# Values of fourteen batches of the second cross-attention projected while experts are chosen and kept in HBM; its transposes one half step later

## What was changed

Values of batches 2 to 15 are no longer projected inside the second cross-attention. While experts are chosen and tokens scattered, TensorE multiplies the unrounded context by the value weights (four plain matmuls of 256 columns in a batch, in place of twelve of rounded parts), ScalarE copies the result out of PSUM, and it is stored in HBM, 256 KB a batch; the context for this is loaded anew, 256 KB a batch. In the attention a transfer brings the values of a batch back. Transposes follow three half steps behind scores (before: two), weighing of values two half steps later than before; VectorE combines one half step later and drains outputs at even half steps instead of odd ones. Some semaphores elsewhere are merged, with the same order of work.

```diff
+VT = 4
+EARLY = 2
+STORED = (B - EARLY) // 2 * 16
+V_AT = (EARLY + 1, EARLY + 2)
...
     b, n = divmod(j, 2 * C)
-    item = {1: (b + 1, 0), 2: (b + 1, 1), 3: (b, "v")}.get(n)
+    item = {1: (b + 1, 0), 2: (b + 1, 1)}.get(n)
...
+        vx = at("vx", 16, [P, VT, C, SK])
+        v_made = at("v_made", 28, [P, 2, 2, D])
...
+        v_parts = nc.dram_tensor("v_parts", (B, P, 2 * D), F32, kind="Internal").ap()
...
+            def load_value_context(b):
+
+                sl = (b - EARLY) % VT
+                sp.dma_start(vx[:, sl], a["ctxT"][b].rearrange("p (c n) -> p c n", c=C)).then_inc(s_vx[sl], 16)
+
+            def load_values(b):
+
+                sp.wait_ge(s_vmove[b % 2], STORED)
+                sp.wait_ge(st["l1x"]["pv_done"], C * (b - 1))
+                sp.dma_start(vs[:, b % 2].rearrange("p h d -> p (h d)"), v_parts[b]).then_inc(s_vmove[b % 2], 16)
...
-                    sp.wait_ge(st["l1x"]["kv_filled"], kv_order(2)[b - CT, "v"] + 1)
+                    sp.wait_ge(st["l1x"]["kv_filled"], kv_order(2)[b - CT, 1] + 1)
...
             sp.dma_start(W["l1x"][:, 0:6], a["w_l1x"].rearrange("p (w c d) -> p w c d", w=6, c=C)).then_inc(s_w[1], 16)
+            sp.wait_ge(s_zero, ZERO)
+            for b in range(EARLY, EARLY + VT):
+                load_value_context(b)
             sp.wait_ge(s_w_free, 3)
             sp.dma_start(W["l1a"][:, 0], a["w_l1a"].rearrange("p (c d) -> p c d", c=C)).then_inc(s_w[0], 16)
-            sp.wait_ge(s_scat, 16 * TOP * TILES)
-            load_tokens(0)
-            load_tokens(1)
+            for b in range(EARLY, B):
+                if b == B - 2:
+                    sp.wait_ge(s_scat, 16 * TOP * TILES)
+                    load_tokens(0)
+                    load_tokens(1)
+                sp.wait_ge(s_vmade, b - EARLY + 1)
+                sp.dma_start(v_parts[b], v_made[:, b % 2].rearrange("p h d -> p (h d)")).then_inc(s_vmove[b % 2], 16)
+                if b + VT < B:
+                    load_value_context(b + VT)
...
-            for b in range(CT, B):
-                load_split(b)
-            sp.wait_ge(st["l1x"]["kv_filled"], B * 3)
+            for b in range(EARLY, B):
+                if b + 1 < B:
+                    load_split(b + 1)
+                load_values(b)
+            sp.wait_ge(st["l1x"]["kv_filled"], 2 * B + EARLY)
...
                 def values(u):
                     spread_inverse(s, u)
                     pe.wait_ge(s["pt_drained"], 2 * u + 2)
-                    pe.wait_ge(s["kv_drained"], order[u // C, "v"] + 1)
+                    if u // C < EARLY:
+                        pe.wait_ge(s["kv_drained"], order[u // C, "v"] + 1)
+                    else:
+                        pe.wait_ge(s_vmove[u // C % 2], STORED + (u // C - EARLY) // 2 * 16 + 16)
                     weigh_values(s, u)
 
-                for j in range(2 * UNITS + 4):
+                for j in range(2 * UNITS + 6):
                     if j < 2 * UNITS:
                         scores(j)
                     for b, item in kv_half(j):
                         project_kv(b, item)
-                    if 0 <= j - 2 < 2 * UNITS:
-                        transposes(j - 2)
-                    if j % 2 == 0 and j >= 4:
-                        values(j // 2 - 2)
+                    if 0 <= j - 3 < 2 * UNITS:
+                        transposes(j - 3)
+                    if j % 2 == 0 and 0 <= j // 2 - 3 < UNITS:
+                        values(j // 2 - 3)
...
+            def project_values(batches):
+
+                for b in batches:
+                    sl = (b - EARLY) % VT
+                    pe.wait_ge(s_vx[sl], ((b - EARLY) // VT + 1) * 16)
+                    bank = ringA.to_fill(pe)
+                    for part in range(2):
+                        for c in range(C):
+                            i = pe.matmul(ps[:, bank, part * D:(part + 1) * D], vx[:, sl, c, part * P:(part + 1) * P],
+                                          W["l1x"][:, 3, c, :], start=(c == 0), stop=(c == C - 1))
+                    i.then_inc(s_fa, 1)
+
+            wait_weights("l1x")
+            project_values(range(EARLY, V_AT[0]))
             pe.wait_ge(s_sel, 1)
             bank = ringD.to_fill(pe)
             pe.matmul(ps[:, bank, 0:TILES * E], k("earlier"), rt[:, 0, :], start=True, stop=True)
             pe.matmul(ps[:, bank, TILES * E:2 * TILES * E], k("all"), rt[:, 0, :], start=True, stop=True).then_inc(s_fd, 1)
 
+            project_values(range(V_AT[0], V_AT[1]))
             pe.wait_ge(s_gw, 1)
             for h in range(2):
                 bank = ringA.to_fill(pe)
@@ -923,7 +973,9 @@
                 i = pe.matmul(ps[:, bank, t % 2 * D:(t % 2 + 1) * D], gwT[:, t * P:(t + 1) * P], bb2[:], start=True, stop=True)
                 if t % 2:
                     i.then_inc(s_fd, 1)
+            project_values(range(V_AT[1], B))
             pe.wait_ge(s_dd, ringD.fills)
+            pe.wait_ge(s_da, ringA.fills)
...
-                for j in range(2 * UNITS + 3):
+                for j in range(2 * UNITS + 4):
                     if j == 2 * UNITS + 2:
                         deviation_rms(slice(0, 6))
-                    if j >= 3:
-                        evac(j - 3)
+                    if j >= 4:
...
+            def drain_early_values(batches):
+
+                for b in batches:
+                    bank = ringA.to_drain(act)
+                    wge(act, s_vmove[b % 2], (b - EARLY) // 2 * 16)
+                    act.activation(v_made[:, b % 2].rearrange("p h d -> p (h d)"), ps[:, bank, :], ACT.Copy).then_inc(s_da, 1)
+                    act.wait_ge(s_da, ringA.drains)
+                    act.sem_inc(s_vmade, 1)
+
             act.wait_ge(s_router, 1)
             act.activation(router[:, 1], router[:, 0], ACT.Exp).then_inc(s_router, 1)
+            drain_early_values(range(EARLY, V_AT[1]))
             for h in range(2):
                 bank = ringA.to_drain(act)
                 act.activation(gwT[:, h * BANK:(h + 1) * BANK], ps[0:E, bank, :], ACT.Copy).then_inc(s_da, 1)
@@ -1409,7 +1471,9 @@
                 act.sem_inc(s_gwT, 1)
             for q in range(1, 3):
                 for n in range(CH):
+                    drain_early_values(range(V_AT[1] + 2 * q - 2 + n, V_AT[1] + 2 * q - 1 + n))
                     round_weights(0, q, n)
+            drain_early_values(range(V_AT[1] + 4, B))
...
-                for j in range(2 * UNITS + 4):
+                for j in range(2 * UNITS + 7):
                     if j < 2 * UNITS:
                         maxes(j)
                     if 0 <= j - 1 < 2 * UNITS:
                         sums_inverse(j - 1)
-                    out, new = (j - 5) // 2, (j - 3) // 2
+                    out, new, drained = (j - 7) // 2, (j - 3) // 2, (j - 8) // 2
                     if j % 2 and 0 <= out < UNITS:
                         copy_inverse(s, out)
-                    if j % 2 and 0 <= out < UNITS:
                         scale_values(s, out)
                     if j % 2 and 0 <= new < UNITS:
                         dve.wait_ge(s["sums_ready"], 2 * new + 2)
                         widen_inverse(s, new, ri[:, new % 4, :].rearrange("p (r m) -> p r m", m=2)[:, :, 0])
-                    if j % 2 and 0 <= out < UNITS:
-                        extract_even(s, out, None)
-                    if 0 <= j - 1 < 2 * UNITS:
-                        combine(j - 1)
-                    if j % 2 and 0 <= out < UNITS:
-                        extract_odd(s, out)
+                    if j % 2 == 0 and 0 <= drained < UNITS:
+                        extract_even(s, drained, None)
+                    if 0 <= j - 2 < 2 * UNITS:
+                        combine(j - 2)
+                    if j % 2 == 0 and 0 <= drained < UNITS:
+                        extract_odd(s, drained)
```

More of the change, by code:

```diff
@@ L135, in kv_order @@
             order += kv_half(j)
-    assert len(order) == B * (maps + 1)
+    assert len(order) == (2 * B if maps == 1 else 2 * B + EARLY)
     return {item: n for n, item in enumerate(order)}
@@ L273, in build @@
         ident = k("ident")
-        s_in = {n: sem("in_" + n) for n in ("x0", "x1", "con", "vec", "rows_mask", "router")}
+        s_in = {n: sem("in_" + n) for n in ("x0", "x1", "con_vec", "rows_mask", "router")}
         s_w = [sem(f"weights_in_{i}") for i in range(2)]
@@ L300, in build @@
             st[n] = {m: sem(f"{n}_{m}") for m in (
-                "qk_ready", "s_done", "mx_ready", "exp_done", "pt_filled", "pt_drained",
-                "pv_done", "o_drained", "kv_drained", "ri_ready") + (() if n == "l0x" else ("p_ready",))
-                + (("kv_filled", "even_ready", "sums_ready", "r_copied", "o_scaled", "w_split") if n in ("l0x", "l1x") else ("km_ready", "max_ready", "sum_ready", "proj_filled", "proj_drained"))
+                "s_done", "mx_ready", "exp_done", "pt_filled", "pt_drained",
+                "pv_done", "o_drained", "kv_drained", "ri_ready") + (() if n == "l0x" else ("p_ready", "qk_ready"))
```

(35 more changed lines are left out.)

## The program it belongs to

```python
attn1 = softmax(einsum('bhqd,bhkd->bhqk', q1, k1) * SCALE)
attn2 = softmax(einsum('bhqd,bhkd->bhqk', q2, k2) * SCALE)
diff_attn = attn1 - (lambda_1 - lambda_2 + LAMBDA_INIT) * attn2
x = einsum('bhqk,bhkd->bhqd', diff_attn, v1)      # v1 = ctx @ kv1_w[D:].T, 16 heads of 16
x = rms_norm(x) * norm_w @ proj_w.T + proj_b
```

## Baseline

| | |
|---|---|
| time, median of 3 runs | 1012.97 us (1010.83 to 1013.58) |
| the profiled execution: time, span | 1009.64 us, 1007.8 us |
| TensorE busy | 844.3 us, 84% |
| VectorE busy | 766.0 us, 76% |
| ScalarE busy | 590.2 us, 59% |
| mean granted TensorE clock | 0.912 |
| 345 to 360 us (tokens scattered): TensorE busy, granted clock | 0.00 us, 0.50 |
| 744 to 809 us (five batches of the second cross-attention): TensorE, VectorE, ScalarE busy | 63.35, 52.41, 56.61 us of 65 |

### Profiler output for the unedited kernel

The page is one execution under the profiler, slowest core; times in us unless marked ns, Lnnn a source line. Parts: engine busy times, 40 slices in busy tenths (PEclk is TensorE's granted clock), DMA queues, the critical chain, the costliest instruction groups (busy, mean ns, idle before and its releaser), DMA issues.

```text
span 1007.8 us, 20130 instructions
## 1 busy us (share of the span) xinstructions
PE 844.3 (84%) x7412; PEld 701.0 (70%) x7412; DVE 766.0 (76%) x1774; ACT 590.2 (59%) x1475; POOL 144.2 (14%) x218
## 2 busy tenths in 40 slices
PE   7899998777886349999998177999999987588997
PEld 5688885454565239999998134777777766468786
DVE  4789886895595728888885757788888869699994
ACT  4688883743554226777773135888888865134423
POOL 0000001040040420000004400111111100034324
PEclk9999999977998559999999775999999977899998
DMA  7353210302300145666633203011111030000000
GB/s 256 127 205 110 97 44 5 123 2 101 131 3 11 42 156 200 220 214 240 239 141 106 73 0 126 22 43 44 42 26 42 22 126 1 0 1 1 1 17 26
DMA packets 33815, 85.26 MB, mean 85 GB/s; under 512 B 5817, under 2 KB 15553, under 8 KB 29249
## 3 DMA queue, kind: packets, MB, share of 16 engines
q1 hardware_dynamic: 28112, 75.99, 21.2%
q0 software_dynamic: 1536, 4.20, 1.3%
q10 hardware_dynamic: 4080, 3.93, 1.1%
HBM read 62.61 MB, written 19.40 MB: 81 GB/s over the span
## 4 chain that ended last, share of the span: by engine, by line
PE 56%; DVE 26%; ACT 9%; issue 4%; POOL 3%; DMA 2%; SPq 0%; ACTq 0%; DVEq 0%; POOLq 0%
PE ps L606 20%; PE ps L966 8%; PE ps L636 7%; PE ps L642 5%; PE ps L585 4%; ACT e L1250 3%; DVE big_b L2129 3%; PE ps L650 3%; DVE big_b L2130 2%; DVE mx L1701 2%; DVE big_b L2120 2%; DVE big_b L2134 2%; POOL moe_in L2181 2%; PE ps L796 2%; DVE self_max L1773 1%
## 5 line engine op out<-in xcount | busy, mean ns | idle before, releaser
L1250 ACT ACTIVATE e<-ps,mx 128x256 f32<-128x256 f32 x256 | 119.5, 482 | 38.0 <-DVE mx L1701 37.9
L636 PE MATMUL ps<-kts,QM 32*128 32x256 f32 x768 | 94.8, 416 | 10.2 <-ACT e L1250 5.1
L1701 DVE TENSOR_REDUCE mx<-ps 128x4 f32<-128x1024 f32 x64 | 78.3, 1224 | 27.1 <-PE ps L636 26.3
L636 PEld LDWEIGHTS ps<-kts,QM 32*128 32x128 f32 x768 | 57.3, 191 | 30.5 <-issue 18.5
L1989 DVE TENSOR_TENSOR w_lo<-big_a,w_hi 128x1024 fp32r<-128x1024 f32 x60 | 73.0, 1223 | 4.0 <-ACT w_hi L1396 3.9
L1427 ACT ACTIVATE gact<-ps,bb1s 128x256 f32<-128x256 f32 x120 | 50.4, 471 | 39.4 <-PE ps L606 22.5
L1396 ACT ACTIVATE w_hi<-big_a 128x1024 fp32r<-128x1024 f32 x60 | 63.2, 1060 | 16.0 <-PE ps L966 15.7
L606 PE MATMUL ps<-xb_hi,w_hi 128*128 128x256 f32 x240 | 69.5, 289 | 3.0 <-DVE xb_lo L1972 1.6
L606 PE MATMUL ps<-xb_lo,w_hi 128*128 128x256 f32 x240 | 68.0, 283 | 0.0
L606 PE MATMUL ps<-xb_hi,w_lo 128*128 128x256 f32 x240 | 68.0, 283 | 0.0
L966 PE MATMUL ps<-w_hi,h_hi 128*128 128x256 f32 x240 | 67.2, 280 | 0.3 <-DVE h_lo L1982 0.3
(11 more groups left out here) (243 smaller groups left out, 2550.0 us busy)
## 6 DMA issues: line engine op xcount, KB each, us to landing
big_a<-in_we SPq DMA_DIRECT2D x30, 1024.0 KB, 6.5
ctxs<-in_ctxT SPq DMA_DIRECT2D x16, 256.0 KB, 3.5
ctx_parts<-ctx_hi SPq DMA_DIRECT2D x16, 256.0 KB, 2.0
ctx_parts<-ctx_lo SPq DMA_DIRECT2D x16, 256.0 KB, 2.5
ctx_hi<-ctx_parts SPq DMA_DIRECT2D x16, 256.0 KB, 2.7
ctx_lo<-ctx_parts SPq DMA_DIRECT2D x16, 256.0 KB, 3.0
moe_in<-big_b SPq DMA_DIRECT2D x5, 768.0 KB, 4.7
xs<-moe_in SPq DMA_DIRECT2D x15, 256.0 KB, 5.2
```

The costliest lines, as they stand in the source:

```text
L636: return pe.matmul(ps[:, bank, half * SK:(half + 1) * SK], QM[32 * r:32 * r + 32, mp, g, b * 2 * S:(b + 1) * 2 * S], kts[32 * r:32 * r + 3 ...
L1250: i = act.activation((e1, e2)[mp][:, u % 4, r * SK:(r + 1) * SK], ps[:, r, mp * SK:(mp + 1) * SK], ACT.Exp, bias=mx[:, u % 4, n:n + 1], ac ...
L1701: dve.tensor_reduce(mx[:, u % 4, 4 * hp:4 * hp + 4], ps[:, 2 * hp:2 * hp + 2, :].rearrange("p r (m n) -> p (r m) n", m=2), X_AXIS, ALU.max ...
```

## Timing with the edit

Run time went up by 1.5%.

The changed kernel takes 1026.74 us (1022.03 to 1027.76, 4 runs) where the kernel before takes 1011.9 us beside it: a ratio of 1.0152, with a 95% interval of 1.0105 to 1.0199. It is slower by about 15 us. The profiled execution has a span of 1026.0 us (before: 1007.8 us), 18.2 us more.

A forecast was written before the change was run, and what follows sets the result against it. TensorE was taken to set the pace where the change gains. Ten batches at 1.5 us and four at about 1.0 us gave 19 us; the end cost 3 less 2 us, moved work zero: 1013 - 18 = 995 us, between 982 and 1006.

The forecast's parts named there:

- The fall of the clock: Second cross-attention: TensorE with less to do gets half its clock, 3.2 us more for 14 batches, 1058 us; slower: 0.06.
- the wait: Second cross-attention: transposes three half steps behind scores find input ready, removing 1.35 us from 12.56 us, leaving 11.21 us.
- the forecast 11.5 us: Batch time in the second cross-attention: 11.21 us plus a little given back by the scores, maxima and exponentials ring.
- the first half of this step: Second cross-attention: without value projection, a 13.01 us batch takes 12.56 us, as batch 1 did in the old loop.
- The moved work: Value matmuls, stores and loads where TensorE idles until 368.89 us, 14 times four matmuls; counted as zero.
- crowding: Before the experts: stores and loads of moved values may crowd the scatter, so experts begin up to 4 us later.
- a warmer clock: Experts' first 48 matmuls: moved work may lift the clock, bringing 7.92 us down towards 5.7 us, a gain of 2 us.
- The end of the loop: End of second cross-attention: last values two half steps later, 3 us more; last value projection gone, 2 us less.

## Review

### Why the kernel became slower, and the prediction wrong

The forecast was 995 us, faster by 18 us, with 0.06 for a slower kernel; measured was 1026.7 us, slower by 1.5%.

**The main cause is TensorE's clock.** With the value projections out of the loop of the second cross-attention, TensorE waits 1.19 us in every batch for VectorE, and three times in the loop, just behind that wait, its granted clock falls from 1.0 (2.4 GHz) to 0.5 (1.2 GHz) for about 13 us. A batch then takes 17.3 us in place of 12.4 us, and each episode costs 6.0 us, 18 us in all; at the end of the loop another stretch at 0.60 follows (before: 0.79). What shows it is a kernel that differs only in four useless matmuls per batch (of the identity, their result read by nobody) put into that wait: from 640 to 810 us its clock stayed at 1.0, its batches took 12.39 us, and the whole took 0.9974 of the kernel before (interval 0.9941 to 1.0006) where the changed one took 1.0152. The Trainium skill describes this kind of loss on its page "TensorE: Matmul & The Clock Gate", section "A second HAM failure mode: psum-queue depth-cycling": in another kernel, one in bf16, short idle times that come again and again between groups of matmuls make the clock swing between its two levels. The trace here agrees: it swings between 1.0 and 0.5 in a loop whose longest single wait for VectorE is 1.2 us.

**The fall of the clock was named, and priced as unlikely.** The forecast had it as its strongest case against, at 1058 us, and set it aside because one batch of the kernel before, which projects no values either, had kept the full rate. One batch was no evidence for fourteen: the changed kernel also kept the rate behind its first such wait, at 641.6 us, and lost it behind the second, at 654.0 us. The price was off as well: it put all 14 batches at half clock, 3.2 us each, while the clock came back each time and three batches paid most, about 17.3 us in place of 12.4 us.

**The step that failed first was the wait.** The forecast took 1.35 us off a batch of 12.56 us, because transposes three half steps behind scores were to find their input ready. But the change moves VectorE's combination by one half step too. When TensorE comes to the transposes of half step j - 3, behind the scores of j, their combination still stands in VectorE's queue behind the maxima of j - 1, whose scores TensorE has only just finished, and the transposes still wait, 1.19 us. A batch at the full rate therefore took 12.39 us, not the forecast 11.5 us, and the gain there was 0.62 us a batch, not 1.5 us. With early values and the old order a batch took 12.55 us, as batch 1 of the kernel before had: the first half of this step held, and the new order took off 0.16 us more, where some 1.06 us had been forecast. With the combination put ahead of the maxima the wait went, and the kernel took 0.9966 of before; a batch then took 12.04 us, since two other waits opened, 0.53 us for ScalarE to drain projected keys and 0.25 us for the exponentials of the half step two before. So even with the wait away, the forecast 11.5 us was not reached.

**Taking out the projection and reordering are different things.** Early values with the old order took 1.0152 of before, with the clock falling as in the whole change. The new order with values projected in the loop took 0.9970, with the clock at 1.0 and 12.62 us a batch in place of 13.01 us. So it was the removed work that had kept TensorE fed in the old loop.

**The moved work was counted as free, and costs 4 us.** The forecast allowed up to 4 us for crowding and set 2 us of a warmer clock against it. In the changed kernel the experts' first matmuls begin 4.3 us later, and 48 of them take 7.44 us where they took 7.92 us: 0.5 us back, not 2. The reason is a chain of its own, not the scatter, which was done only 0.8 us later: 38% of the 40.1 us ahead of the experts' first matmuls are matmuls of values, 18% their stores (3.6 us each, two buffers), 10% context loads (4.0 us). Added to the old kernel without any use of the result, the moved work cost 0.36% (0.13% to 0.59%).

**The end of the loop.** The forecast had 3 us more for later values and 2 us less for the last projection. The stretch from the second half step of the last batch to the output projection grew by 5.1 us, from 19.2 to 24.3 us. In the kernel with four useless matmuls a batch it took 21.0 us, at a clock of 0.8 in place of 0.6; by this comparison some 1.8 us of the growth belongs to the changed loop itself and 3.3 us to the clock.

With the clock held, the parts nearly cancel: about 7.5 us gained in 13 batches of the loop (162.9 us against 170.3 us), where the forecast had 19 us for 14, 4 to 5 us lost before the experts and 1.8 us at the end. The kernel with the useless matmuls agrees with that: it took 0.9974 of before, with an interval that reaches no change. Whether a value pipeline with more buffers would lose nothing before the experts was not tried.

### What to carry to other kernels

Work that keeps TensorE busy in a stage that other engines are about to limit may be worth more than its own time: before taking it out, list the waits that will open, and read the granted clock of the stage first when the result is worse. When a consumer is moved one step later to get rid of a wait, check that its producer was not moved with it: what counts is the producer's place in its own engine's queue. And idle time of an engine is not free room for work that has to go through two buffers and the DMA queues; count the whole chain of matmuls, drain, store and load, and what is queued behind it.

### What the hardware showed beyond expectation

The granted clock fell in a loop in which TensorE did nothing for 1.19 us once in 12.4 us, stayed at 0.5 for about 13 us, and came back by itself; with four useless matmuls in that wait (1.16 us in the trace) it did not fall once between 640 and 810 us. With that wait gone and two shorter ones in its place (0.53 and 0.25 us), it fell once between 648 and 810 us. Waits of the same length did not bring it down every time: of 14 such waits from 640 to 826 us, three were followed by a fall. What decides between them is left open.
